# Graph attention edge stage: 18 of every 64 source rows fetched by one-hot products on TensorE instead of by indirect DMA

## The diff under test

In every chunk the last 18 columns, in three groups of six, are no longer gathered by DMA. The node table's features are split into three bf16 parts that add up to the float32 value, kept in SBUF as four blocks of 128 partitions by 16 features by 32 low indices. For each column VectorE makes a one-hot row of 512 (the source row's upper bits) and a mask of 32 (its lower bits); TensorE transposes the one-hot in four blocks; ScalarE copies it to SBUF; twelve matmuls (four blocks, three parts) add up 512 values (16 features of 32 rows) in PSUM; ScalarE copies them out; VectorE multiplies by the mask, sums over the 32, and computes the row's 4 logits anew from its features. This selection runs one chunk ahead of the chain, the one-hots two ahead, and ScalarE's exponential stands in its program after the sixth column of the chunk two later.

```diff
-def edge_softmax(nc, g, q):
+def edge_softmax(nc, g, q, att_src):
     C = 64
+    GROUPS, PER_GROUP = 3, 6
+    ON_PE = GROUPS * PER_GROUP
+    BY_DMA = C - ON_PE
+    PARTS, BLOCKS, BANKS = 3, 4, 4
+    LOW = TILES // BLOCKS
+    WIDE = LOW * CH
...
             def _(pool):
...
-                        for c in range(C):
+                        for c in range(BY_DMA):
                             nc.gpsimd.indirect_dma_start(
...
+            @block.tensor
+            def _(pe):
+                def turn(n, t):
+                    if t % PER_GROUP == 0:
+                        pe.wait_ge(hot_ready, n * GROUPS + t // PER_GROUP + 1)
+                    for b in range(BLOCKS):
+                        m = nc.tensor.transpose(turn_p[t % 2][:, b * P:(b + 1) * P], hot[:, t, b * P:(b + 1) * P], g.identb[:])
+                    m.then_inc(turned, 1)
+
+                def fetch(n, t, k):
+                    wait_apart(pe, copied, n * ON_PE + t + 1, pe_passed)
+                    pe.wait_ge(fetched_in, n * ON_PE + t + 1)
+                    for b in range(BLOCKS):
+                        for p in range(PARTS):
+                            m = nc.tensor.matmul(banks[(k * ON_PE + t) % BANKS][:], hotT[:, t % 2, b * P:(b + 1) * P],
+                                                 parts[p][:, b].rearrange("p c u -> p (c u)"),
+                                                 start=b == 0 and p == 0, stop=b == BLOCKS - 1 and p == PARTS - 1)
+                    m.then_inc(bank_full, 1)
+
+                def two(n, last):
+                    for k in range(2):
+                        for t in range(ON_PE):
+                            if t < ON_PE - 1:
+                                turn(n + k, t + 1)
+                            elif not last or k == 0:
+                                turn(n + k + 1, 0)
+                            fetch(n + k, t, k)
...
             @block.scalar
             def _(act):
...
+                def two(n, first):
                     for k in range(2):
-                        act.wait_ge(diff_ready, 2 * i + k + 1)
-                        nc.scalar.activation(soft.diff[:], soft.diff[:], ACT.Exp).then_inc(exped, 1)
+                        for t in range(ON_PE):
+                            turned_out(n + k, t)
+                            if t > 0:
+                                take(n + k, t - 1, k)
+                            elif k > 0 or not first:
+                                take(n + k - 1, ON_PE - 1, 1 - k)
+                            if t == PER_GROUP and not first:
+                                exps(n + k - 2)
...
             def _(v):
...
+                def prepare(n, j):
+                    group = n * GROUPS + j
+                    src = q.src_row.bitcast(I32)[:, ds(n * C + BY_DMA + j * PER_GROUP, PER_GROUP)]
+                    tiles = slice(j * PER_GROUP, (j + 1) * PER_GROUP)
+                    vec.tensor_scalar(place_i[:, 0, :], src, 5, None, ALU.logical_shift_right).then_inc(placed, 1)
+                    vec.tensor_scalar(place_i[:, 1, :], src, LOW - 1, None, ALU.bitwise_and).then_inc(placed, 1)
+                    v.wait_ge(placed, 4 * group + 2)
+                    vec.tensor_copy(place[:], place_i[:]).then_inc(placed, 1)
+                    v.wait_ge(placed, 4 * group + 3)
+                    vec.tensor_scalar(place[:, 0, :], place[:, 0, :], -BLOCKS * P / 2, None, ALU.add).then_inc(placed, 1)
+                    v.wait_ge(placed, 4 * group + 4)
+                    vec.tensor_tensor(mask[:, tiles, :], bc(lows[:], 1, PER_GROUP), bc(place[:, 1, :], 2, LOW),
+                                      ALU.is_equal).then_inc(hot_masked, 1)
+                    for t in range(PER_GROUP):
+                        m = vec.tensor_scalar(hot[:, j * PER_GROUP + t, :], nodes[:], place[:, 0, t:t + 1], None, ALU.is_equal)
+                    m.then_inc(hot_ready, 1)
+                    v.wait_ge(hot_ready, group + 1)
+
+                def select(n, j, k):
+                    group = n * GROUPS + j
+                    at = fetched[:, (k * GROUPS + j) % 2]
+                    to = rows[:, k, BY_DMA + j * PER_GROUP:BY_DMA + (j + 1) * PER_GROUP, :]
+                    v.wait_ge(fetched_in, n * ON_PE + (j + 1) * PER_GROUP + BANKS)
+                    v.wait_ge(hot_masked, group + 1)
+                    vec.tensor_tensor(at, at, bc(mask[:, j * PER_GROUP:(j + 1) * PER_GROUP, :], 2, CH), ALU.mult).then_inc(weighed, 1)
+                    v.wait_ge(weighed, 3 * group + 1)
+                    vec.reduce_sum(to[:, :, 0:CH], at, AX.X).then_inc(selected, 1)
+                    v.wait_ge(selected, group + 3)
+                    vec.tensor_tensor(prod[:], to[:, :, 0:CH], bc(att[:], 1, PER_GROUP), ALU.mult).then_inc(weighed, 1)
+                    v.wait_ge(weighed, 3 * group + 2)
+                    vec.reduce_sum(to[:, :, CH:TAB], prod[:].rearrange("p t (h e) -> p t h e", h=HEADS2), AX.X).then_inc(weighed, 1)
+                    v.wait_ge(weighed, 3 * group + 3)
...
-                    v.wait_ge(gathered[k], 16 * C * i + 16 * C)
+                    v.wait_ge(gathered[k], 16 * BY_DMA * i + 16 * BY_DMA)
...
+                for j in range(GROUPS):
+                    prepare(0, j)
+                for j in range(GROUPS):
+                    select(0, j, 0)
+                    prepare(1, j)
                 with v.Fori(0, NI - 1) as i:
                     for k in range(2):
+                        for j in range(GROUPS):
+                            select(2 * i + k + 1, j, 1 - k)
+                            prepare(2 * i + k + 2, j)
                         chunk(2 * i + k, k, i, True)
-                for k in range(2):
-                    chunk(2 * (NI - 1) + k, k, NI - 1, False)
+                for j in range(GROUPS):
+                    select(2 * NI - 1, j, 1)
+                chunk(2 * (NI - 1), 0, NI - 1, False)
+                chunk(2 * NI - 1, 1, NI - 1, False)
```

More of the change, by code:

```diff
@@ L2642, in edge_softmax @@
         soft = RunningSoftmax(st, P, C)
+        hot = g.GT[:, 4 * C * ST:4 * C * ST + ON_PE * BLOCKS * P].rearrange("p (t v) -> p t v", v=BLOCKS * P)
+        fetched = g.XT[:, TOKENS // 2:TOKENS // 2 + 2 * PER_GROUP * WIDE].rearrange(
+            "p (s t c u) -> p s t c u", s=2, t=PER_GROUP, c=CH)
+        free = TOKENS // 2 + 2 * PER_GROUP * WIDE
+        parts = [room.bitcast(BF16).rearrange("p (b c u) -> p b c u", b=BLOCKS, c=CH) for room in (
+            flat[:, 2 * C * TAB:2 * C * TAB + TILES * CH // 2], g.XT[:, free:free + TILES * CH // 2],
+            g.XT[:, free + TILES * CH // 2:free + TILES * CH])]
+        rest = g.XT[:, TOKENS // 2:TOKENS // 2 + TILES * CH].rearrange("p (b c u) -> p b c u", b=BLOCKS, c=CH)
+        att = st.sb("att", [P, CH])
+        prod = st.sb("prod", [P, PER_GROUP, CH])
+        nodes_i, nodes = st.sb("nodes_i", [P, BLOCKS * P], I32), st.sb("nodes", [P, BLOCKS * P], BF16)
+        lows_i, lows = st.sb("lows_i", [P, LOW], I32), st.sb("lows", [P, LOW])
+        place_i, place = st.sb("place_i", [P, 2, PER_GROUP], I32), st.sb("place", [P, 2, PER_GROUP])
+        mask = st.sb("mask", [P, ON_PE, LOW])
+        hotT = st.sb("hotT", [P, 2, BLOCKS * P], BF16)
+        turn_p = [st.ps(f"turn_p{m}", [P, BLOCKS * P], BF16) for m in range(2)]
+        banks = [st.ps(f"bank{m}", [P, WIDE]) for m in range(BANKS)]
+        (split, numbered, att_in, placed, hot_masked, hot_ready, turned, copied, bank_full, fetched_in, weighed, selected, pe_passed,
+         act_passed) = (
+            st.sem(n) for n in ("split", "numbered", "att_in", "placed", "hot_masked", "hot_ready", "turned", "copied", "bank_full",
+                                "fetched_in", "weighed", "selected", "pe_passed", "act_passed"))
         own, idx_ready, rows_used, passed, diff_ready, exped, state_ready, starts_used = (
@@ L2651, in _ @@
                 dst = q.t_state[0:EDGES, :].rearrange("(p f) c -> p f c", p=P)
+                sp.dma_start(att[:], att_src.rearrange("h e -> (h e)").partition_broadcast(P)).then_inc(att_in, 16)
                 sp.sem_inc(stored[0], 16)
@@ L2665, in _ @@
             def _(pool):
+                nc.gpsimd.iota(nodes_i[:], pattern=[[1, BLOCKS], [BLOCKS, P]], base=-BLOCKS * P // 2,
+                               channel_multiplier=0).then_inc(numbered, 1)
+                nc.gpsimd.iota(lows_i[:], pattern=[[1, LOW]], base=0, channel_multiplier=0).then_inc(numbered, 1)
                 with pool.Fori(0, NI) as i:
@@ L2673, in _ @@
                                 in_offset=bass.IndirectOffsetOnAxis(ap=idx[:, k, c:c + 1], axis=0)).then_inc(gathered[k], 16)
+            @block.tensor
[23 more added lines that the diff above has]
+                            fetch(n + k, t, k)
+                pe.wait_ge(split, 2 * PARTS - 1)
+                turn(0, 0)
+                with pe.Fori(0, NI - 1) as i:
+                    two(2 * i, False)
+                two(2 * NI - 2, True)
@@ L2675, in _, with turned_out @@
```

(57 more changed lines are left out.)

## The program it belongs to

```python
h = (x_flat @ W_gat).reshape(M, HEADS, NUM_EXPERTS)      # M = 16384, 4 heads of 4
src = jnp.concatenate([edge_index[0], loops])
dst = jnp.concatenate([edge_index[1], loops])
a_src = (h * att_src).sum(-1)
a_dst = (h * att_dst).sum(-1)
e = jax.nn.leaky_relu(a_src[src] + a_dst[dst], negative_slope=0.2)
e_max = jax.ops.segment_max(e, dst, num_segments=M)
ee = jnp.exp(e - e_max[dst])
denom = jax.ops.segment_sum(ee, dst, num_segments=M)
alpha = ee / (denom[dst] + 1e-16)
msg = h[src] * alpha[:, :, None]
agg = jax.ops.segment_sum(msg, dst, num_segments=M).reshape(M, HEADS * NUM_EXPERTS) + b_gat
```

## Baseline

| | us |
|---|---|
| time, median of 3 runs (8283.68 to 8296.59) | 8285.5 |
| the profiled execution's own time | 8282.37 |
| its span | 8280.7 |
| PE busy / PEld busy | 3927.6 / 2149.6 |
| DVE busy | 4182.8 |
| ACT busy | 2115.6 |
| POOL busy | 2859.6 |

### Profiler output for the unedited kernel

How to read it: one execution, slowest core, us unless ns; L and a number is a source line. 1 busy time by engine, 2 the same in 40 slices (tenths; PEclk the granted TensorE clock), 3 DMA queues, 4 the chain that set the end, 5 groups by cost and what they waited for, 6 DMA issues and landing times. The chain is left out here.

```text
span 8280.7 us, 89843 instructions
## 1 busy us (share of the span) xinstructions
PE 3927.6 (47%) x34427; PEld 2149.6 (26%) x34493; DVE 4182.8 (51%) x7893; ACT 2115.6 (26%) x3488; POOL 2859.6 (35%) x2788
## 2 busy tenths in 40 slices
PE   4869699583459999200000000000000057949998
PEld 2732466221236666200000000000000015833332
DVE  7879888787338887301111111111111246657776
ACT  3534434433236666100000000000000034223332
POOL 0000100000780000377777777777777511000000
PEclk7879899796679999555555555555555578969999
DMA  0000000121100000001111111111111000000000
GB/s 13 2 5 16 19 18 8 30 67 34 12 19 2 2 2 7 31 11 17 16 21 16 16 20 16 16 21 17 16 20 16 11 4 3 3 14 1 1 1 21
DMA packets 147588, 120.73 MB, mean 15 GB/s; under 512 B 81426, under 2 KB 131763, under 8 KB 145395
## 3 DMA queue, kind: packets, MB, share of 16 engines
q0 software_dynamic: 82048, 29.29, 4.4%
q1 hardware_dynamic: 65134, 85.59, 3.4%
q10 hardware_dynamic: 12, 0.39, 0.0%
HBM read 42.61 MB, written 37.86 MB: 10 GB/s over the span
## 5 line engine op out<-in xcount | busy, mean ns | idle before, releaser
L2671 POOL DMA_INDIRECT X<-gat_node_table,edges_idx x2048 | 2167.5, 1058 | 677.2 <-issue 672.0
L767 PE MATMUL gates_gt<-identb,GT 128*128 128x128 bf16 x64 | 6.3, 266 | 3289.8 <-DVE GT L758 3288.5
L767 PEld LDWEIGHTS gates_gt<-identb,GT 128*128 128x128 bf16 x64 | 5.0, 120 | 3291.1 <-DVE GT L758 3288.6
L2695 DVE COPY edges_idx<-X 128x64 int32 (+1 forms) x32 | 6.2, 197 | 1462.9 <-DMA X<-gat_node_table,edges_idx 1462.8
L2680 ACT ACTIVATE edges_diff<-edges_diff 128x512 f32<-128x512 f32 x32 | 20.1, 629 | 2805.7 <-issue 2805.7
L1399 ACT ACTIVATE GT<-attc_sc,attc_nm 128x256 f32<-128x256 f32 x1024 | 399.6, 480 | 87.3 <-DVE attc_nm L1465 72.4
L989 DVE TENSOR_TENSOR expd_act_out<-expd_act_out,expd_h 128x1024 f32<-128x1024 f32 x256 | 312.6, 1221 | 201.9 <-ACT expd_act_out L957 201.8
L2621 DVE TENSOR_TENSOR_SCAN GT<-edges_decay,GT,edges_addend 128x64 f32<-128x64 f32 x640 | 213.0, 377 | 396.7 <-issue 323.9
L1464 DVE TENSOR_REDUCE attc_mx<-attc_sc 128x4 f32<-128x1024 f32 x256 | 313.4, 1224 | 169.5 <-PE attc_sc L1322 105.0
L957 ACT ACTIVATE expd_act_out<-expd_hp 128x1024 f32<-128x1024 f32 x256 | 261.9, 1023 | 526.1 <-PE expd_hp L879 526.1
L1413 ACT ACTIVATE GT<-attc_sct 128x1024 f32<-128x1024 f32 x256 | 262.1, 1024 | 492.3 <-PE attc_sct L1333 302.8
(11 more groups left out here) (730 smaller groups left out, 9246.7 us busy)
## 6 DMA issues: line engine op xcount, KB each, us to landing
X<-gat_node_table,edges_idx POOLq DMA_INDIRECT x2048
gat_states<-GT SPq DMA_DIRECT2D x32, 768.0 KB
XT<-XT SPq DMA_DIRECT2D x32, 256.0 KB
XT<-XT SPq DMA_DIRECT2D x64, 128.0 KB
XT<-XT SPq DMA_DIRECT2D x128, 64.0 KB
gat_starts<-nodes_zeros SPq DMA_DIRECT2D x4, 1088.0 KB
attb_q<-attb_rows SPq DMA_DIRECT2D x256, 2.0 KB
XT<-XT SPq DMA_DIRECT2D x128, 32.0 KB
```

The lines of the kernel that those rows point to most:

```text
L2671: nc.gpsimd.indirect_dma_start(out=rows[:, k, c, :], out_offset=None, in_=q.t_table, in_offset=bass.IndirectOffsetOnAxis(ap=idx[:, k, c:c ...
```

## Timing with the edit

Slower: a run takes 1.7% more time than it did.

The kernel takes 8,429.5 us (median, 8,421.1 to 8,438.6) against 8,285.7 before: a ratio of 1.017, 95% interval 1.0159 to 1.0181. It is 144 us slower, where 420 us less were forecast.

What follows compares the result with a forecast made beforehand. GpSimd's gathers bound the stage; after the change VectorE and GpSimd would be nearly level: 32 x 72 = 2,304 us plus about 120 gives 2,424 against 2,845, some 420 less. Kernel 7,860 us, range 7,520 to 8,350.

Steps and rivals of the forecast that it cites:

- The gathers that leave GpSimd: Edge stage, GpSimd: 46 gathers a chunk at 1.39 us make 64 us, 25 us less a chunk, 800 us over 32 chunks.
- TensorE's work: Selecting 18 columns by matmuls and transposes: about 2.7 us a column, 49 us a chunk at full clock.
- The 95 us named for half clock: TensorE's selection of a chunk's 18 columns: some 95 us at half clock, from which it has to rise.
- VectorE's work: Per chunk: 33 us for three selection groups, 26 us of its own work and a 10 us gap, about 71 us.
- taking the longest of three engine times for the chunk: Edge-stage chunk: about 72 us, with VectorE (about 71) and GpSimd (64) nearly level, above TensorE's 49.
- The fill: Start of the stage: about 120 us more to split the table and select two chunks ahead before the first chain.
- The strongest rival named: VectorE's 45 new operations a chunk, issued every 1.4 us, cost 63 us not 33: chunk 100 us, kernel about 8,700 us.

## Looking back

### Why the prediction was wrong

A chunk is 64 columns of 128 rows. GpSimd still gathers 46 of them; the other 18 are selected on TensorE, copied out by ScalarE, and masked and summed by VectorE before its chain of scans on the chunk. An engine learns that another is done by a signal, the rise of a semaphore's count.

**The gathers that leave GpSimd: right.** 46 gathers in place of 64 were priced at 64 us a chunk. They measured 1.12 us and 0.30 of issue each, 65 us. GpSimd was free to take 65 us, and idled 27 us more.

**TensorE's work: right for TensorE by itself.** 49 us a chunk were forecast; with all but one of a chunk's gathers left out, a chunk took 50.6 us, TensorE busy 397 of 400 us at a granted clock of 1.00 (2.4 GHz). The 95 us named for half clock lie near the 92 measured by chance: TensorE was busy only 229 to 251 of every 400 us there, at a granted clock of 0.79 to 0.82.

**VectorE's work: the total too high.** A group of six columns was put at 11 us and measured about 10.5 (product 3.36, reduction 3.35, six one-hots 1.7). The chain was put at 26 us and a gap of 10; it measured 15.5 us, as its slow scans now come right after a pause of the gathers. Some 47 us in all, not the 71 forecast (whose stated terms, 33, 26 and 10, add up to 69), and VectorE does not bound the stage.

**The step that failed: taking the longest of three engine times for the chunk, as if the engines did not slow each other.** The chunk was put at 72 us, with nothing for the wait between TensorE's sums and ScalarE's copies of them, and measured 92. The main cause is that GpSimd's indirect gathers, once they have run without a pause for some 13 to 25 us, hold up the completion of TensorE's instructions: 1.4 us an instruction, 44 us for a column that otherwise costs 2.81, and signals up to 39 us late. ScalarE's copies, VectorE's selection and its chain wait for those signals, and GpSimd then waits for the chain to free its buffer; only in that pause, 27 us a chunk, do the signals catch up. Four measurements show it. With one gather a chunk and every other wait kept the kernel took 7,191 us (chunk 50.6); with 23 gathers 7,570 us (62.9). With 46 plain DMAs of the same size in place of the gathers it took 7,096 us from SyncE and 7,093 us from GpSimd (50.6 both). The fixed order of the waits adds nothing to TensorE's own time: it is the same in the runs with 50.6 us.

**The fill: undersized for the same reason.** 120 us were allowed for splitting the table and selecting two chunks ahead. The first chain began 232 us after the first gather, because three columns took 108 us beside the gathers of two chunks; with plain DMAs it began some 130 us after the stage's first DMA. From the first gather to the last scan the stage took 3,008 us, against 2,864 before: these 144 us are the whole loss. The forecast was 2,424 in place of 2,845.

**The strongest rival named had the right pace on the wrong engine.** It saw that VectorE's late scans start only every 1.4 us, feared that pace for VectorE's 45 new operations, and came to 100 us a chunk and 8,700 us. That this lies near the 92 and 8,430 measured is luck in part: VectorE works only 47 us of a chunk. The scans were off the critical path before, so the pace cost nothing; but it was a sign in the trace that engines beside the gathers are held up (that both delays have one cause is likely by the shared 1.4 us and not shown by a run), and the change put 576 TensorE instructions a chunk beside them.

An instruction fetch would be another reading of engines that stall in a loop: the Trainium skill ("Runtime: NRT & Kernel Launch", instruction fetch mechanics) says that a taken branch out of the loaded pages forces a fetch by DMA. The trace speaks against it: from 4000 to 6200 us it has packets of the gathers' queue and of SyncE's, and none of an instruction queue.

What stays open: why the indirect form does this and a plain DMA from the same engine and queue does not (the index or the scattered rows), and where in the chip the completions queue. The profiler's own recording may take part: beside unbroken gathers the trace holds only some 2 of 16 landing counts a gather, beside plain DMAs all 16. The times of the kernel after and of every run here have a span and a granted clock from the profiler beside them, so none shows what happens without it.

### What to carry to other kernels

Before work is moved to an idle engine, look for signs that the engine left behind slows its neighbours: instructions without waits that start at a fixed pace longer than they last (0.38 us every 1.4 us here) can be such a sign, even off the critical path. When an engine seems to wait for a DMA of an earlier stage, the releaser is unknown; compare when the producer's instruction is recorded as done with when the consumer starts. Here the rows chosen by TensorE kept their own price of 2.81 us a column only where indirect gathers did not run beside them, or in the pauses between. The one run that fetches every row and beats the kernel before (7,910 us against 8,300) multiplies one bf16 part in place of three, so that its values are rounded.

### What the runs showed of the hardware

- Beside unbroken indirect gathers (128 rows of 80 bytes, one every 1.25 us) a TensorE instruction completes every 1.4 us, by 44 us for a column of 32 instructions and 22 us for one of 16 (with one bf16 part in place of three); VectorE's scans in the kernel before started every 1.4 us too. The effect sets in 13 to 25 us after the gathers begin and is gone 6 us after the 46 of a chunk end, 14 us after the unbroken 92 at the start.
- A plain DMA of the same size takes GpSimd 0.54 us and SyncE 0.49 us (22.58 / 46), against 0.94 and 0.30 of issue for an indirect one; beside 92 plain ones in a row a TensorE column still takes 2.81 us.
- The converse contention, seen in GpSimd's timeline of the kernel after:

```profile
5053.74 0.94 POOL L2702 DMA_INDIRECT X<-gat_node_table,edges_idx  x1 [0.30 <-issue]
5054.99 3.20 POOL L2702 DMA_INDIRECT X<-gat_node_table,edges_idx  x1 [0.30 <-issue]
5058.49 0.94 POOL L2702 DMA_INDIRECT X<-gat_node_table,edges_idx  x1 [0.30 <-issue]
```

  The gather of 3.20 us stands beside VectorE's product of 3.36 us (from 5054.01), which reads two tiles. The Trainium skill ("SBUF — State Buffer", SBUF: two separate sides) says that a VectorE operation with two inputs in SBUF and a GpSimd operation that reads SBUF lock each other out for a whole instruction. The trace agrees, with some 2.3 us for that gather: all 91 gathers of the stage that took over 2 us stand beside such a product, and of the 1,472 plain DMAs from GpSimd, which read no index, none took over 0.72 us. It does not decide here, as GpSimd has 27 us to spare.
- TensorE's clock pays for the pauses: in the kernel after the granted clock is 0.50 (1.2 GHz) from 5000 to 5010 us, where TensorE does nothing, and 1.00 (2.4 GHz) from 5030 to 5070, where it is busy 8.6 to 10 of every 10 us. The first products after a wait take nearly twice as long (1.06 us for two against 0.59). With one gather a chunk and TensorE busy 397 of 400 us it stays at 1.00.
